# Feed-forward kept token-major behind its second layer, in six steps instead of nine

**Profiler page.** The page is one execution under the profiler, slowest core; times in us unless marked ns, Lnnn a source line. Parts: engine busy times, 40 slices in busy tenths (PEclk is TensorE's granted clock), DMA queues, the critical chain, the costliest instruction groups (busy, mean ns, idle before and its releaser), DMA issues. The chain is left out here.

```text
span 676.9 us, 12722 instructions; the slowest of 8 cores (672.7 to 676.9 us)
## 1 busy us (share of the span) xinstructions
PE 591.9 (87%) x4079; PEld 463.8 (69%) x4079; DVE 527.2 (78%) x1493; ACT 378.8 (56%) x733; POOL 463.2 (68%) x563
## 2 busy tenths in 40 slices
PE   5999999999997999999999999769899878827577
PEld 4765556565664887887877887668888877405567
DVE  3777877777767888888888888949988854589964
ACT  3575576676755556556566556547787642123331
POOL 3357666667556889999999999833887633257770
PEclk9999999999999899999999999989999998555656
DMA  7300000000002111100512101000000000000000
GB/s 217 89 2 1 2 0 2 1 1 1 2 0 67 33 31 46 51 32 32 139 65 63 33 33 31 1 1 1 1 2 1 1 2 1 0 1 1 5 5 9
DMA packets 12593, 17.12 MB, mean 25 GB/s; under 512 B 2112, under 2 KB 9200, under 8 KB 12400
## 3 DMA queue, kind: packets, MB, share of 16 engines
q1 hardware_dynamic: 12528, 16.32, 8.4%
HBM read 15.92 MB, written 0.33 MB: 24 GB/s over the span
## 5 line engine op out<-in xcount | busy, mean ns | idle before, releaser
L1071 POOL TENSOR_TENSOR qry_weigh<-qry_qf,qry_ksb 128x512 f32<-128x512 f32 x64 | 97.2, 1519 | 0.7 <-issue 0.5
L1120 ACT ACTIVATE qry_qf<-qry_qf 128x512 f32<-128x512 f32 x64 | 40.2, 628 | 86.1 <-DVE qry_qf L1000 86.1
L533 POOL TENSOR_TENSOR key_half<-key_sq 128x256 f32<-128x256 f32 x64 | 46.9, 732 | 58.7 <-ACT key_sq L771 58.7
L1228 PEld LDWEIGHTS mid_O<-w_G,qry_qnT 128*128 128x128 f32 x512 | 61.8, 191 | 4.6 <-ACT qry_qnT L1145 1.9
L1075 POOL TENSOR_TENSOR qry_wsum<-qry_weigh 128x256 f32<-128x256 f32 x64 | 59.9, 936 | 6.5 <-DVE qry_den L1007 1.6
L1228 PE MATMUL mid_O<-w_G,qry_qnT 128*128 128x128 f32 x512 | 62.6, 275 | 1.5 <-ACT qry_qnT L1145 1.5
L667 PE MATMUL mid_E<-key_arg,w_h 128*128 128x512 f32 x128 | 60.0, 592 | 0.0
L379 DVE TENSOR_REDUCE key_rmax<-mid_D 128x1 f32<-128x512 f32 x64 | 43.9, 686 | 17.4 <-PE mid_D L91 17.4
L1063 POOL TENSOR_TENSOR qry_shift<-qry_sq 128x256 f32<-128x256 f32 x64 | 47.0, 734 | 13.4 <-ACT qry_sq L1114 13.4
L1012 DVE SCALAR_TENSOR_TENSOR qry_qn<-qry_qf,qry_den 128x1024 f32<-128x1024 f32 x32 | 51.6, 1612 | 1.1
L396 DVE TENSOR_TENSOR key_arg<-mid_D,key_diag 128x512 f32<-128x512 f32 x64 | 44.3, 692 | 2.2
(11 more groups left out here) (307 smaller groups left out, 1775.1 us busy)
## 6 DMA issues: line engine op xcount, KB each, us to landing
qry_ksb<-ks_rows SPq DMA_DIRECT2D x16, 512.0 KB, 4.1
w_wq<-in_L_ffn_w_q SPq DMA_DIRECT2D x1, 1024.0 KB, 11.4
w_x<-in_L_attn_x SPq DMA_DIRECT2D x1, 768.0 KB, 11.5
w_G<-in_L_attn_Wk SPq DMA_DIRECT2D x1, 512.0 KB, 4.3
w_G<-in_L_attn_Wq SPq DMA_DIRECT2D x1, 512.0 KB, 6.6
w_G<-in_L_attn_Wv SPq DMA_DIRECT2D x1, 512.0 KB, 10.8
w_G<-in_L_attn_Wo SPq DMA_DIRECT2D x1, 512.0 KB, 12.5
w_down<-in_L_ffn_down_embed SPq DMA_DIRECT2D x1, 512.0 KB, 10.3
```

The source lines that it names most:

```text
L533: nc.gpsimd.tensor_tensor(half[:, u, :, :], heads[:, :, 0:DH // 2], heads[:, :, DH // 2:DH], ADD).then_inc(sq_halved, 1)
L1071: nc.gpsimd.tensor_tensor(weigh[:, cols], qf[:, n % 3, cols], ksb[:, b % 2, cols], MUL).then_inc(weighed, 1)
L1228: last = nc.tensor.matmul(pO[:, 0, 0:D], qnT[:, p, :], kv[:, b, p, :], start=(p == 0), stop=(p == PAIRS - 1))
```

**Old kernel.**

| what | value |
|---|---|
| measured time, median of 3 | 677.85 us (677.37 to 677.95) |
| profiled execution | 678.67 us, span of its slowest core 676.9 us |
| busy over the span | PE 87%, DVE 78%, ACT 56%, POOL 68% |
| bias passes of the first layer (L1423) begin at | 481.53, 487.29, 493.18 us |
| 128x256 passes of ScalarE (L1451), late steps, begin at | 538.37, 543.31 us |
| ELU minimum (L1366, DVE, 128x1024) | 782 ns each, 16 times |
| gated sum (L1343, DVE, 128x256) | 393 ns each, 16 times |
| POOL sum of 128x256 in other stages (L533, L1063) | 732 and 734 ns each |
| a pair of transposes (L1474, L1551) | next one starts 0.22 us later |
| POOL index fill (L1406), 128x1024 | 1051 ns each, 8 times |

**Computes.**

```python
h = _layernorm(x) * (1 + ca) + sa
x = x + ga * encoder(h)         # sa, ca, ga, sb, cb, gb: rows per batch element, [16, 1, 128]
h = _layernorm(x) * (1 + cb) + sb
x = x + gb * experts(h)

def encoder(x):                 # x [16, 256, 128]
    ...                         # kernel-feature attention, 16 heads
    out1 = _layernorm(x + attn_out, ln1_g, ln1_b)
    h = jax.nn.elu(out1 @ W1 + b1)           # 512 hidden
    return _layernorm(out1 + h @ W2 + b2, ln2_g, ln2_b)

def experts(x):                 # q is normalised over all 16 x 256 tokens
    q = batchnorm(x @ w_q)      # 2 x 8 x 128, so the covariance of x over all tokens is needed
    ...                         # product keys, top 8 of 32 x 32 per head
    h = softmax(scores) * gelu(x @ down_embed[indices])
    return sum(h * up_embed[indices])
```

**Modification.** Behind the second layer everything stays tokens by channels. Gate, scale and shift are then rows: the table of modulation vectors is transposed once in the query stage, stored to DRAM, and four rows of it per batch element (`GAG`, `GAB`, `SB`, `CB1`) are loaded over all partitions, three elements ahead. VectorE centres and multiplies by the row in one instruction, adds the scaled result to `x` in another; GpSimd adds the two shift rows; ScalarE scales by the inverse deviation. The four transpose pairs and the passes between them go, the covariance is step 5 instead of 8, and the stage's engines run to iteration `BATCH + 4` instead of up to `BATCH + 8`. Only the two local elements are transposed for the experts. The ELU is formed as max(min(exp(z - 1), 1), z) with z one higher, without a minimum ahead of the exponential; the constant goes into the biases in the key stage. The down products come in halves of four blocks in two banks. The index fill comes in 16 pieces instead of 8. The second gated copy of the up rows is made at the beginning of the experts instead of the end of the fold.

```diff
             if b == BIAS:
                 dve.wait_ge(bias_moved, 1)
-                V.tensor_tensor(w["b1"][:], w["b1"][:], moved, SUB)
+                V.tensor_tensor(bias2[:, 0:1], bias2[:, 0:1], moved[:, 0:1], SUB).then_inc(bias_made, 1)
+            if b == BIAS + 1:
+                dve.wait_ge(bias_moved, 2)
+                V.scalar_tensor_tensor(w["b1"][:], w["b1"][:], 1.0, moved, ADD, SUB)
             if inside(b, BATCH):
...
+                    last = nc.tensor.matmul(moved[:, 0:1], w["w2"][:, f, :], w["ones"][:, 0:1], start=(f == 0), stop=(f == FC - 1))
+                last.then_inc(bias_moved, 1)
+            if b == BIAS + 1:
+                pe.wait_ge(bias_made, 1)
+                for f in range(FC):
...
+            if b == MOD_TILE:
+                sp.wait_ge(mod_copied, 1)
+                sp.dma_start(mod_rows, mod_out).then_inc(mod_stored, 16)
+                sp.wait_ge(mod_stored, 16)
...
+            if n == MOD_TILE:
+                dve.wait_ge(mod_turned, 1)
+                nc.vector.tensor_copy(mod_out, pO[:, 1, 0:P]).then_inc(mod_copied, 1)
...
+                    nc.tensor.transpose(pO[:, 1, 0:P], w["mod"][:].rearrange("p b v -> p (b v)"), ident[:]).then_inc(mod_turned, 1)
...
+    O1_KEPT, HID_KEPT, ROWS_KEPT = 4, 3, 3
...
+    TURN0, FIRST, HIDDEN, SECOND, GATED, COV = 0, 1, 2, 3, 4, 5
...
+    EH = EB // 2
+    pG = [banks["K"][:, i, :].rearrange("p (e t) -> p e t", e=EH) for i in range(2)]
+    DOWN_HALVES = {BATCH + 1: (0, 1), BATCH + 2: (2, 3), BATCH + 3: (4, 5, 6, 7)}
+    GELUS = {BATCH + 1: (0, 1), BATCH + 2: (2, 3), BATCH + 3: (4, 5), BATCH + 4: (6, 7)}
+    IOTA_FIRST, IOTA_PIECES = 4, 16
 
...
+        def centre(i, b, k):
+
+            dve.wait_ge(agg[i], (b + 1) * JT)
+            wait_free(dve, used[i], b, depth=1)
+            wait_rows(dve, b)
             for j in range(JT):
-                last = nc.vector.tensor_scalar(xn[i][:, j, :], sources[i](b, j), mv[i][:, b % 2, j, 0:1], rs[i][:, b % 2, j:j + 1], SUB, MUL)
-            last.then_inc(xn_ready[i], 1)
+                last = nc.vector.scalar_tensor_tensor(ct[i][:, j, :], sources[i](b, j), mv[i][:, b % 2, j, 0:1], rows_of(b, k), SUB, MUL)
+            last.then_inc(centred[i], 1)
+
+        def add_gated(b):
+
+            dve.wait_ge(rstd[1], b + 1)
+            dve.wait_ge(centred[1], b + 1)
+            dve.wait_ge(x_biased, b + 1)
+            for j in range(JT):
+                n = b * JT + j
+                last = nc.vector.scalar_tensor_tensor(w["x"][:, n, :], ct[1][:, j, :], rs[1][:, b % 2, j:j + 1], w["x"][:, n, :], MUL, ADD)
+            last.then_inc(gated, 1)
 
         def normalise_x1(b):
 
...
-            b = it - SUM2
-            if inside(b, BATCH):
-                dve.wait_ge(y_back, b + 1)
-                nc.vector.tensor_tensor(w["x"][:, b * JT:(b + 1) * JT, :], pY[:, 1, :, :], w["x"][:, b * JT:(b + 1) * JT, :], ADD).then_inc(xm_ready, 1)
-            normalise_x1(it + AHEAD)
-            normalise(2, it - TURN2)
-            normalise(1, it - GATED)
-            b = it - SUM2
-            if inside(b, BATCH):
-                dve.wait_ge(xm_ready, b + 1)
-            gather(2, b)
-            aggregate(2, b)
+            gate = it - GATED
+            if inside(gate, BATCH):
+                centre(1, gate, R_GAG)
             b = it - HIDDEN
             if inside(b, BATCH):
 
                 dve.wait_ge(e_ready, b + 1)
-                wait_free(dve, x2_ready, b)
-                nc.vector.scalar_tensor_tensor(hid[:, b % 2, :, :], ez[:, b % 2, :, :], -1.0, z[:, b % 2, :, :], ADD, MAX).then_inc(hid_ready, 1)
+                nc.vector.scalar_tensor_tensor(hid[:, b % HID_KEPT, :, :], hid[:, b % HID_KEPT, :, :], 1.0, z[:, b % 2, :, :],
+                                               MIN, MAX).then_inc(hid_ready, 1)
+            if inside(gate, BATCH):
+                add_gated(gate)
+            normalise_x1(it + AHEAD)
+            if inside(gate, BATCH):
+                dve.wait_ge(gated, gate + 1)
+                gather(2, gate)
+                aggregate(2, gate)
+                centre(2, gate, R_CB1)
             b = it - SECOND
             if inside(b, BATCH):
-                dve.wait_ge(x2_ready, b + 1)
-            gather(1, b)
-            b = it - FIRST
-            if inside(b, BATCH):
-                dve.wait_ge(z_ready, (b + 1) * FC)
-                wait_free(dve, hid_ready, b)
-                nc.vector.tensor_scalar(ez[:, b % 2, :, :], z[:, b % 2, :, :], 0.0, None, MIN).then_inc(min_ready, 1)
-            aggregate(1, it - SECOND)
+                dve.wait_ge(sum_ready, b + 1)
+                gather(1, b)
+                aggregate(1, b)
...
         def body(it, par, pair):
+            rsigma(1, it - GATED)
             b = it - TURN0
             if inside(b, BATCH):
                 pool.wait_ge(o1_ready, 2 * b + 2)
                 nc.gpsimd.tensor_tensor(o1s[1][:, b % 2, :], o1T[:, b % O1_KEPT, :], o1s[0][:, b % 2, :].bitcast(F32), SUB).then_inc(o1_split, 1)
-            rsigma(2, it - SUM2)
-            rsigma(1, it - SECOND)
+            b = it - COV
+            if inside(b, BATCH):
+                pool.wait_ge(scaled, b + 1)
+                wait_rows(pool, b)
+                nc.gpsimd.tensor_tensor(h2[:, b % 2, :, 0:D], h2[:, b % 2, :, 0:D], bc(rows_of(b, R_SB), 1, JT), ADD).then_inc(h2_ready, 1)
+            rsigma(2, it - GATED)
+            b = it - SECOND
+            if inside(b, BATCH):
+                wait_rows(pool, b)
+                nc.gpsimd.tensor_tensor(x_of(b), x_of(b), bc(rows_of(b, R_GAB), 1, JT), ADD).then_inc(x_biased, 1)
 
             if IOTA_FIRST <= it < IOTA_FIRST + IOTA_PIECES:
                 n = P // IOTA_PIECES
                 first = (it - IOTA_FIRST) * n
                 nc.gpsimd.iota(w["iotaE"][:, first:first + n, :], [[1, n], [0, HALF]], base=first, channel_multiplier=0,
                                allow_small_or_imprecise_dtypes=True)
...
     def scalar(act):
...
+        def scale(b):
+
+            act.wait_ge(rstd[2], b + 1)
+            act.wait_ge(centred[2], b + 1)
+            wait_free(act, cov_ready, b)
+            for j in range(JT):
+                last = nc.scalar.activation(h2[:, b % 2, j, 0:D], ct[2][:, j, :], ACT.Identity, scale=rs[2][:, b % 2, j:j + 1])
+            last.then_inc(scaled, 1)
+
         def keep_z(b):
 
-            if inside(b, BATCH):
-                act.wait_ge(f1_ready, b + 1)
-                wait_free(act, hid_ready, b)
+            act.wait_ge(f1_ready, b + 1)
+            wait_free(act, hid_ready, b)
+            for f in range(FC):
+                nc.scalar.activation(z[:, b % 2, f, :], pF[:, f, :], ACT.Identity, bias=w["b1"][:, f:f + 1]).then_inc(z_ready, 1)
+
+        def exponential(b):
+
+            act.wait_ge(z_ready, (b + 1) * FC)
+            wait_free(act, sum_ready, b, depth=HID_KEPT)
+            nc.scalar.activation(hid[:, b % HID_KEPT, :, :], z[:, b % 2, :, :], ACT.Exp, bias=w["ln1"][:, 2:3]).then_inc(e_ready, 1)
+
+        def body(it, par, pair):
+            if inside(it - TURN0, BATCH):
+                keep_o1(it - TURN0)
+            if inside(it - COV, BATCH):
+                scale(it - COV)
+            if inside(it - FIRST, BATCH):
+                keep_z(it - FIRST)
+                exponential(it - FIRST)
+            b = it - COV
+            if inside(b, LOCAL):
+                act.wait_ge(h2_turned, b + 1)
+                nc.scalar.activation(w["h2T"][:, b, :], pXf[:, 0:JT, :].rearrange("p j d -> p (j d)"), ACT.Copy).then_inc(h2_kept, 1)
+            for k in GELUS.get(it, ()):
+                act.wait_ge(g_ready, k + 1)
+                nc.scalar.activation(w["act_e"][:, k // 2, EH * (k % 2):EH * (k % 2 + 1), :], pG[k % 2], ACT.Gelu_apprx_tanh).then_inc(gelu_ready, 1)
+
+        return body
+
...
+        def second(b):
+
+            pe.wait_ge(hid_ready, b + 1)
+            wait_free(pe, centred[1], b)
+            if b == 0:
+                pe.wait_ge(queries["qn_kept"], 2 * TILES)
+            for j in range(JT):
+                tok = slice(j * P, (j + 1) * P)
                 for f in range(FC):
-                    nc.scalar.activation(z[:, b % 2, f, :], pF[:, f, :], ACT.Identity, bias=w["b1"][:, f:f + 1]).then_inc(z_ready, 1)
-
...
+                    nc.tensor.matmul(pX[b % 2][:, j, :], hid[:, b % HID_KEPT, f, tok], w["w2"][:, f, :], start=(f == 0), stop=False)
+                last = nc.tensor.matmul(pX[b % 2][:, j, :], o1T[:, b % O1_KEPT, tok], ident[:], start=False, stop=True)
+            last.then_inc(sum_ready, 1)
+
+        def covariance(b):
+
+            pe.wait_ge(h2_ready, b + 1)
+            if b == 0:
+                pe.wait_ge(w_kept, NB)
+            if b < LOCAL:
+                wait_free(pe, h2_kept, b, depth=1)
+                for j in range(JT):
+                    last = nc.tensor.transpose(pXf[:, j, :], h2[:, b % 2, j, 0:D], ident[:])
+                last.then_inc(h2_turned, 1)
```

(202 more changed lines are left out.)

109 lines of the change are left out of this document (44 added, 65 removed).

**After the run.** Slower: a run takes 0.81% more time than it did.

The changed kernel takes 683.67 us (median; 681.8 to 684.21), the kernel before 677.85 us: ratio 1.0081, 95% interval 1.0068 to 1.0095. It is slower by 0.8%, where 666 us were forecast. A few executions, one of the changed kernel here (722.87 us), ran with the cores of one die or both at a lower granted clock, 0.79 to 0.80 on that die here; they count in the medians, and the ratios and intervals leave them out.

The account below looks back on a forecast made before the run. PE and DVE bound the feed-forward together before; the bound was to move to POOL. From 677.85 us, minus 11 (drain), minus 2.1 (fold), plus 1.5 (full steps) gave 666.2; predicted 666.0 us, 80% range 659 to 673 us.

Parts of the forecast that it names:

- The bound moves to POOL, 5.6 us of work, and the full step stays near 5.8 us: Feed-forward full steps: POOL, with 5.6 us of work per step, becomes the bound; the step stays near 5.8 us.
- the term for the full steps: Feed-forward steps: 1 to 2 us lost, entered in the sum as 1.5 us.
- The last three steps took 4.9 us before: Last three full steps of the feed-forward: 4.9 us before, each expected to grow by 0.5 us.
- The drain falls from 28 to 17 us: Last bias pass to covariance copy: 28.2 us and eight further steps become about 17 us and four, saving 11 us.
- The fold loses 2.1 us: Fold: the second gated-row product no longer delays the last scale, 2.1 us less; in the experts it lies where POOL waits.
- Rows by DMA stay hidden: Feed-forward: stored and loaded rows stay hidden behind three buffers, with no time entered in the sum.
- The other side: POOL's sums and DVE's two-input products exclude each other: sixteen steps grow 1.2 us each, 683.9 us; slower given chance 0.05.

**Why the prediction was wrong.**

The change replaced the transposes behind the second feed-forward layer by VectorE and GpSimd (POOL) work on rows. Forecast were 666 us (range 659 to 673); measured were 683.67 us against 677.85 us before. A step is the time from one batch element to the next in the full pipeline; the drain is what follows the last element's bias pass, up to the covariance copy. On VectorE the gated sum is a pair of instructions that adds the scaled second norm to `x`; on POOL the split forms the low part of the first layer's input, and two new sums add the shift rows.

**The main cause.** In the changed kernel each full step is a closed ring that passes between VectorE and POOL twice: statistics on VectorE; the inverse root of one norm, a shift sum, an index fill and the inverse root of another norm (the second root) one behind the other in POOL's queue; then the gated sum, the normalising and again statistics on VectorE. It takes 6.9 us where the step before took 5.85 us, and on it lie instructions that one engine keeps the other from running: the gated pair took 1.46 to 1.54 us beside two POOL sums and takes 0.61 us without them, the variance ahead of the second root 0.73 us where others take 0.22 us. Without these two holds, 0.85 to 0.93 and 0.51 us, the ring would be about 5.5 us, an estimate from these rows, and so below the step before. Eleven steps from the fifth to the sixteenth element cost 11.2 us more. With only the place of the second root in POOL's queue changed, the same work took 675.04 us, 0.4% less than the kernel before; with only a wait that keeps POOL's split and sum away from the gated sum, 676.42 us. With both of these and the fill moved ahead of the roots it was 674.30 us; with the two new sums of POOL cut to one channel of 128, and the rest of them left out, 674.44 us at a step of 6.42 us. The order of one engine's queue decides the sign here.

**"The bound moves to POOL, 5.6 us of work, and the full step stays near 5.8 us": this step failed.** It summed what POOL does and took the largest engine sum for the step, so the term for the full steps was 1.5 us in the forecast. From the first to the sixteenth bias pass the changed kernel lost 9.9 us. The sum of POOL's work was about right: POOL was busy 30.6 us of 40, 5.3 us per step. One of its terms was not work, though: the split, put at 1.23 us from the kernel before, took 0.73 us in the changed kernel. In the steps of the kernel before it had met the ELU instruction too:

```profile
489.60 1.19 DVE L1357 SCALAR_TENSOR_TENSOR ffn_hid<-ffn_ez,ffn_z 128x1024 f32<-128x1024 f32 x1
489.85 1.52 POOL L1399 TENSOR_TENSOR ffn_o1s<-ffn_o1T,ffn_o1s 128x256 fp32r<-128x256 f32 x1 [0.68 <-ACT ffn_o1s L1434]
```

What the sum left out is the waiting: POOL waits 1.5 us per step for the statistics, and VectorE 0.9 us for the root. A sum by engine is a lower bound; the ring is read by following one result around until it comes back. The relief of TensorE, from 36.6 to 29.7 us busy in 40, did not shorten the step.

**"The last three steps took 4.9 us before": wrong.** The two beginnings 4.94 us apart belong to the drain; the bias passes before were 5.85 us apart to the last.

**"The drain falls from 28 to 17 us": the size was off.** It was shorter, but by 4.0 us and not 11. Seven steps follow the last bias pass in the kernel before (from step 1 to step 8), not eight, and four in the changed one. The estimate added durations along one element's way; the drain steps go round the same ring as the full ones, and scale passes of ScalarE began at 548.60, 554.72, 560.46 and 566.03 us, 5.6 to 6.1 us apart. With the second root early the drain took 22.35 us, with the sums narrowed 21.83 us; 17 us were never reached. In the kernel before the 29.8 us are seven steps of 4.3 us on average, so three steps fewer are worth little when each of the four left takes 6 us.

**"The fold loses 2.1 us": this product as forecast, the total partly by luck.** From covariance to folded keys it went from 17.26 to 14.82 us, and the last scale product, which took 2.29 us beside POOL's product (the second gated copy of the up rows), takes 0.16 us. But VectorE also came to its scale product 1.5 us sooner after the covariance copy (12.06 for 13.54 us), and then waited 2.07 us instead of 0.89 us for TensorE's last product of the fold. POOL's product begins 5.45 us into POOL's idle time in the experts, whose stage is 0.5 us longer.

**Rows by DMA stay hidden: right.** They land 3.5 us after issue, and no wait in the profile names them.

**The other side was named, and priced too low.** The strongest way to be slower was told as sums and VectorE products that exclude each other, 1.2 us per step and 683.9 us; measured were 1.06 us per step and 683.67 us. Exclusion is half of what the runs showed, the ring through the queues was not in it, and the nearness of the total is luck: it counted 19 us lost in sixteen steps against 13 us gained, and the profile shows 9.9 us lost in the steps against 6.4 us gained in drain and fold. Being slower got a chance of 0.05, although the rows read already had a VectorE product of two columns held for 2.29 us. It should have been put into the sum: two new two-input instructions on each of two engines per step.

The Trainium skill, page "SBUF — State Buffer", section "SBUF: two separate sides", says that VectorE and GpSimd share one port pair as an exclusive lock, taken for a whole instruction by whoever starts first, on VectorE's side by perf modes and by instructions with two SBUF inputs, the latter only against a GpSimd instruction that reads SBUF. This case's traces agree where the two-input ELU held the variance (1.25 us for 0.22), where the split held the one-input normalising (1.00 us for 0.59), where the centring from PSUM ran its 0.35 us beside the shift sum, and where the index fill, which reads nothing, ran 0.59 us beside the ELU. They do not agree where GpSimd's inverse root came first: with the second root early this 128x2 instruction of 0.71 us began 0.17 us ahead of the ELU in every full step, and the ELU still took its 1.22 us. There the measurement decides: not every earlier GpSimd instruction holds VectorE to its end.

Open are the profile's share of the measured loss (3.1 of 5.8 us), and what the change would give in an order with no meetings. In the 6.2 us step of the kernel with all three moves the shift sum was held for 0.56 us and the normalising for 0.42 us; without these about 5.25 us would be left, an estimate.

**What to carry to other kernels.**

Before work is moved from a full engine to an idle one, follow one result from a tile back to the same place in the next tile, through every in-order queue on the way, and sum that; here the ring was 6.9 us where no engine had more than 5.6 us of work. When VectorE and GpSimd both get two-input SBUF work in one step, write down which of their instructions overlap, and as a first estimate let the one that starts later end no sooner than what it meets, as the variance did beside the ELU here. The order in GpSimd's queue is then the first thing to try: here the place of one call was worth 8.6 us. A length read from a trace can hold a wait already: the split was 1.23 us on average before the change and 0.73 us behind it.

**What the runs showed of the hardware.**

- A meeting of two engines was not shared out here: the 128x2 variance of 0.22 us took 1.25 us when it began 0.04 us behind a 1.22 us ELU instruction, and 0.73 us when it began 0.56 us behind it.
- Time taken off a queue can be given back in full: with the 0.59 us fill moved away, the instruction behind it arrived earlier and was held 0.5 us longer (step 6.91 to 7.02 us).
- A GpSimd instruction that starts first need not hold VectorE: the 128x2 inverse root of 0.71 us began 0.17 us ahead of the two-input ELU instruction, which took 1.22 us as always, while the 128x256 shift sum behind the root was held, 1.29 us for 0.73.
- The mean granted clock of TensorE was 0.91 in 480 to 520 us of the changed kernel and 1.00, the level of 2.4 GHz, before. The steps stayed within 0.1 us of each other (6.85 to 6.95 us): the one from 502.95 to 509.80 us, with the clock at 0.50, the level of 1.2 GHz, in 502 to 504 us, took 6.85 us. So the clock of TensorE did not set the step.
